# A causal attention block: first stage reordered, output transposes a phase later, causal mask of the row maxima added by VectorE

## Chip, cores and metric

One core of a Trainium2 chip runs the whole program. The metric is the device time of one execution in microseconds (us), as the median of several runs. The engines are TensorE (PE in the profile, its weight loads PEld), VectorE (DVE), ScalarE (ACT), GpSimd (POOL) and SyncE (SP), which here issues the DMAs.

## The reference

Four batches of 1024 rows of 1024 values, fp32. Attention with 16 heads of 64 and a feed-forward product run side by side on the same normalised rows, and the result is `x + attention + feed-forward`:

```python
xn = (x - mean) / sqrt(var + 1e-5)               # per row, x is (4, 1024, 1024)
q, k, v = split(xn @ W_qkv.T + b_qkv)            # 16 heads of 64
scores = where(causal, -inf, q @ k.T * 64**-0.5)
attn = softmax(scores) @ v                       # heads joined
a = attn @ W_out.T + b_out
q1, q2 = fp8(xn * scale), fp8(input2 * scale1)   # rounded to float8_e4m3fn
f = (q1 / scale) @ (q2 / scale1)
return x + a + f
```

## The kernel before

Every large product in fp32 accuracy is done in three f16 passes: each operand is split into a high half (ScalarE rounds it to f16) and a low half (VectorE takes the remainder), and `split_product` (lines 786 to 791) sums high x high, high x low and low x high into one PSUM bank. A 128 x 512 output tile over 1024 values is thus 24 matmuls. Operands need their contraction dimension on the partitions, so x and the weights are transposed on TensorE in tiles of four 128 x 128 blocks (`transposed`, line 772) before they are split. The scale factors of the halves are powers of two that come from the largest weight, the largest row norms and the largest biases, found once in the first stage; these maxima over partitions are taken by a reduction on GpSimd.

The order of all work is one list written out by hand, `PROG = whole()`. Each engine walks the list and carries out its own part of each entry; semaphores join them. So an entry's place in the list sets its place in the queue of each engine that it uses, SyncE's DMAs included. The list has these stages.

1. `first_values()` (lines 174 to 225), once. It takes the maximum of W_v (`rv`), the row statistics and normalisation of the eight x tiles of batch 0 (`xs` on VectorE with one power on GpSimd; `xf` transposes and splits a tile), the sums of squares of the other weights on ScalarE (`sq`), the reductions over partitions and the scale factors (`g1`, `g1s`, `g2`, `g2s`), the split of W_v (`sv`) and of the 24 tiles of the other weights (`w`, stored to HBM by `wst`). In 17 units it does the 16 value products of batch 0 (`v`) and, from unit 9 on, the 8 projections of the first two pairs of heads (`proj`), and from unit 12 on it normalises batch 1's x.
2. For each batch b eight phases, one for each pair of heads, `phase(g)` (lines 95 to 166). A phase has 18 slots, 9 units for each head. Each slot has one row-maximum unit of the next pair (`max`, lines 856 to 876: products into a work bank, the causal mask added by a matmul at line 873, the reduction at line 1241), one score unit of this pair (`st`, lines 897 to 902), a quarter of a projection of the pair after the next (`proj`, 6 matmuls), and at fixed slots the probability-times-value products (`pv`, lines 921 to 925), their division (`pvo`), the transposes of the pair's output (`ot`, line 934) and their split (`otl`, line 1280). The row maxima are negated (`mneg`, line 1249), transposed (`mt`, line 881) and stored by a DMA (`ml`) into the rows that the score products add. After each full projection ScalarE and VectorE copy it out of PSUM (`pe`, line 1233 on VectorE). `beside` spreads the fp8 quantisation of x and input2 over the phases, on GpSimd.
3. `outputs(b)`: 16 units of the output projection (`out`, 24 matmuls each), and for batches 0 to 2 the feed-forward units (`ffn`, 8 matmuls each). In the last batch the `ffn` units are fillers of the last two phases. `xql` loads the quantised x for them, on SyncE's queue; `yl` loads the rows of x that are added to the output.
4. `values(b + 1)` (lines 228 to 246): 16 value products, and among them the eight x tiles of the batch after that: `xl` loads, `xs` normalises, `xf` transposes and splits one unit later, `xsw` stores.

PSUM has eight banks: two work banks (`short_bank`, line 302: maxima, their transposes, `ffn` of batches 0 to 2, the last `ot` of a batch), two long banks (projections, values, outputs, other `ot`), three score banks (scores; in the first and value stages the transposes) and one for `pv`. An `ot` takes the long bank that no projection is filling then.

The places in the code: on TensorE `xf`, `sv` and `w` begin near line 793, `mt` is at lines 877 to 881, `ot` at 928 to 935, `out` at 936 to 949; on ScalarE the rounding of x is at 964 to 973, `sq` at 974 to 981; on VectorE the remainder is at 1064 to 1072, `xs` at 1100 to 1113, `g1` to `g2s` at 1114 to 1163, `max` at 1235 to 1244, `otl` at 1275 to 1281; on GpSimd the masks are at 1294, `xs` at 1300 to 1305, `g1` and `g2` at 1308 to 1312. On VectorE the normalisation of a tile is one `tensor_scalar` over 128 x 1024 behind two statistics instructions and two small ones.

## Time and profile before

| | |
|---|---|
| median of 3 runs (lowest to highest) | 2539.73 us (2537.08 to 2545.58) |
| the profiled execution: its time, its span | 2542.48 us, 2540.7 us |
| TensorE busy, share of the span | 2269.0 us, 89% |
| TensorE weight loads | 1244.0 us, 49% |
| VectorE | 1362.0 us, 54% |
| ScalarE | 1024.1 us, 40% |
| GpSimd | 636.8 us, 25% |
| mean granted TensorE clock (1 is 2.4 GHz) | 0.962 |
| the end of the span, the largest shares by line | L789 (split products) 49%, L869 5%, L899 4%, L897 4% |

How to read it: L789 is line 789 of the kernel. A row of the timeline is a run of like instructions on one engine: its start in us from the start of the span, its length, the engine, line and operation, the names of output and inputs, and in brackets how long the engine was idle before and what ended that wait ("issue" is time in which it waited for nothing that the profile shows). A row of the groups has the count, busy time in all, the mean duration of one in ns, and the idle time just before them. Matmuls are pipelined, so the duration of one is longer than the pitch at which they start: 24 matmuls of 128 x 512 take some 5.2 us at the full clock though each is shown with 381 ns.

### The profile page before, as it was taken

To read this page: it belongs to the slowest core of one execution; us is meant where nothing else is said; L and a number is where in the kernel's file an instruction comes from. 1 tells how busy PE (TensorE), PEld (TensorE's weight loads), DVE (VectorE), ACT (ScalarE), POOL (GpSimd) and SP (SyncE) were. 2 spreads that over 40 slices of the span, in tenths; PEclk is the share of its full clock that TensorE was granted. 3 is DMA by queue.
4 is the path that set the end of the run, shared out by engine and by line. 5 is a ranking of instruction groups with operands and counts; after the bars stand their busy time and mean duration, and the time that the engine had idled before them with its cause. 6 is when DMAs were issued, how large, how long until landed. Compare 5 with 4: busy or idle time off the path is not lost.

```text
span 2540.7 us, 43206 instructions
## 1 busy us (share of the span) xinstructions
PE 2269.0 (89%) x17729; PEld 1244.0 (49%) x17729; DVE 1362.0 (54%) x2566; ACT 1024.1 (40%) x1689; POOL 636.8 (25%) x431
## 2 busy tenths in 40 slices
PE   3678569899999999999989999999999999999699
PEld 2344235555554455555554455555554445555354
DVE  5344457777742347666742347666752227776541
ACT  2433135565530026556630026656540026656430
POOL 0000016656312003434212003434212004434300
PEclk9798679999999999999999999999999999999899
DMA  8034432223434422223434321223434202221511
GB/s 331 13 150 163 142 126 83 80 87 118 130 97 169 148 84 53 64 74 97 125 94 173 142 91 53 63 75 96 125 93 174 100 1 64 67 66 47 185 48 52
DMA packets 132327, 263.14 MB, mean 104 GB/s; under 512 B 16908, under 2 KB 66084, under 8 KB 132132
## 3 DMA queue, kind: packets, MB, share of 16 engines
q1 hardware_dynamic: 132132, 260.38, 31.4%
q8 instruction: 141, 2.31, 0.4%
q14 instruction: 54, 0.44, 0.1%
HBM read 153.11 MB, written 56.62 MB: 83 GB/s over the span
## 4 chain that ended last, share of the span: by engine, by line
PE 79%; DVE 10%; issue 4%; ACT 3%; DMA 3%; SPq 1%; POOL 1%; ACTq 0%; DVEq 0%; POOLq 0%
PE long L789 49%; PE work L869 5%; PE scores L899 4%; PE scores L897 4%; PE work L822 3%; PE pv L923 3%; PE pv L921 3%; PE pv L925 3%; DVE max_parts L1241 2%; PE scores L772 2%; DVE p_region L1264 2%; DVE qk_rows L1233 1%; PE long L822 1%; PE work L873 1%; DMA stack_region<-in_L_attn_x_dram 1%
## 5 line engine op out<-in xcount | busy, mean ns | idle before, releaser
L789 PE MATMUL long<-xs_region,wqk_region 128*128 128x512 f16 x3072 | 748.1, 381 | 9.5 <-DVE ot_region L1280 7.1
L1241 DVE TENSOR_REDUCE max_parts<-work 128x1 f32<-128x512 f32 (+3 forms) x768 | 408.6, 554 | 373.2 <-PE work L869 248.6
L1047 ACT ACTIVATE p_region<-scores,scalars 128x512 f16<-128x512 f32 x576 | 394.6, 685 | 469.1 <-PE scores L902 299.5
L789 PEld LDWEIGHTS long<-xs_region,wqk_region 128*128 128x128 f16 x3072 | 290.5, 98 | 334.5 <-issue 9.9
L1316 POOL TENSOR_TENSOR qk_stage<-qk_rows,qk_stage 128x512 f16<-128x512 f32 x128 | 147.8, 1155 | 1113.0 <-ACT qk_stage L1015 1113.0
L1264 DVE TENSOR_TENSOR p_region<-scores,p_region 128x512 f16<-128x512 f32 x576 | 392.1, 681 | 3.7 <-ACT scores L1048 3.7
L1048 ACT ACTIVATE scores<-scores,scalars 128x512 f32<-128x512 f32 x576 | 376.7, 654 | 0.0
L1006 ACT ACTIVATE v_region<-long,scalars 128x512 f16<-128x512 f32 x64 | 44.0, 688 | 606.8 <-PE long L789 606.8
L921 PE MATMUL pv<-v_region,p_region 128*128 128x65 f16 x2304 | 225.8, 193 | 3.0 <-DVE o_rows L1273 3.0
L923 PE MATMUL pv<-v_region,p_region 128*128 128x64 f16 x2304 | 226.0, 195 | 0.0
L925 PE MATMUL pv<-v_region,p_region 128*128 128x65 f16 x2304 | 225.4, 192 | 0.0
L921 PEld LDWEIGHTS pv<-v_region,p_region 128*128 128x128 f16 x2304 | 213.7, 96 | 19.5 <-issue 3.5
L923 PEld LDWEIGHTS pv<-v_region,p_region 128*128 128x128 f16 x2304 | 213.2, 97 | 14.6 <-issue 0.3
L925 PEld LDWEIGHTS pv<-v_region,p_region 128*128 128x128 f16 x2304 | 213.4, 99 | 0.0
L869 PE MATMUL work<-stack_region 128*128 128x128 f16 (+1 forms) x528 | 163.9, 338 | 24.6 <-DVE max_parts L1241 24.3
L789 PE MATMUL long<-wo_region,ot_region 128*128 128x512 f16 x768 | 176.7, 390 | 10.1 <-DVE ot_region L1280 10.1
L897 PE MATMUL scores<-stack_region 128*128 128x512 f16 (+1 forms) x528 | 173.3, 328 | 11.1 <-DMA stack_region<-max_rows 11.1
L789 PE MATMUL long<-wo_region,xs_region 128*128 128x512 f16 x768 | 179.3, 396 | 0.0
L789 PE MATMUL long<-ot_region,xs_region 128*128 128x512 f16 x768 | 177.9, 393 | 0.0
L1212 DVE SCALAR_TENSOR_TENSOR v_region<-long,scalars,v_region 128x512 f16<-128x512 f32 x64 | 48.2, 753 | 231.8 <-ACT v_region L1006 231.7
L899 PE MATMUL scores<-stack_region 66*128 66x512 f16 (+1 forms) x528 | 170.3, 330 | 0.0
L789 PE MATMUL long<-v_region,ot_region 128*128 128x512 f16 x768 | 169.8, 379 | 0.0
(158 smaller groups left out, 2908.5 us busy)
## 6 DMA issues: line engine op xcount, KB each, us to landing
...
```

The source lines that it names most:

```text
L789: ins = pe.matmul(bank[:, :], stationary(a, k), moving(b, k), start=(k == 0 and i == 0), stop=(k == n - 1 and i == 2))
L869: ins = pe.matmul(bank[:, off:off + w], QA[r][h][:, qt * T:(qt + 1) * T], KA[r][h][:, k:k + w], start=True, stop=True)
L897: pe.matmul(bank[:, off:off + w], KA[r][h][:, kb * T:(kb + 1) * T], QA[r][h][:, q0:q0 + w], start=True, stop=False)
L899: ins = pe.matmul(bank[:, off:off + w], KB[r][h][0:D + 2, kb * T:(kb + 1) * T], QB[r][h][0:D + 2, q0:q0 + w], start=False, stop=True)
L921: pe.matmul(PV[:, o:o + D + 1], P[:, pu, 0, q:q + T], V[:, kb, head, 0:D + 1], start=(kb == 0), stop=False, skip_group_check=True)
L923: pe.matmul(PV[:, o:o + D], P[:, pu, 0, q:q + T], V[:, kb, head, D + 1:2 * D + 1], start=False, stop=False, skip_group_check=True)
L925: ins = pe.matmul(PV[:, o:o + D + 1], P[:, pu, 1, q:q + T], V[:, kb, head, 0:D + 1], start=False, stop=(kb == qt), skip_group_check=True)
L1047: act.activation(P[:, u, 0, :], ST[n % 3][:, :], ACT.Exp, scale=s_("e_s"))
L1048: act.activation(ST[n % 3][:, :], ST[n % 3][:, :], ACT.Exp, scale=s_("e_s")).then_inc(st_exp, 1)
L1241: ins = v.tensor_reduce(m_part[:, h, qt, k // CH:k // CH + 1], WK[n % 2][:, off:off + w], AX.X, ALU.max)
L1264: v.tensor_tensor(P[:, u, 1, :], ST[n % 3][:, :], P[:, u, 0, :], ALU.subtract).then_inc(st_free, 1)
L1316: g.tensor_tensor(stage[:, n % 2, 1, :], qk32[:, :], stage[:, n % 2, 0, :], ALU.subtract).then_inc(pj_lo, 1)
```

## The change

1. The x tiles 0 and 1 are loaded ahead of W_v. `xs` is split into `xa` (statistics, on VectorE, with two sets of the small results) and `xn` (power and normalisation, both on GpSimd); tiles are taken two units ahead. The factor 2^10 of the normalised rows moves into the rounding and the remainder of `xf`.
2. The reduction over partitions on GpSimd goes. `gm`, `gt`, `gd`, `gb`, `gs` take its place: reduce per row, transpose on TensorE, take the maximum on VectorE and put it on a diagonal, spread it with a product of ones by that diagonal, copy it out. There are three such groups (`G_COLS`): W_v; W_q, W_k and their biases; W_out.
3. The weight tiles are loaded into the places in which they are split, 24 loads rather than 36. In the first stage the small entries (transposes, maxima, reductions) are gathered and put between the quarters of the projections, which begin one unit earlier.
4. In `values`, the statistics come ahead of the value product and `xf` right behind it, where it came one unit later.
5. The transposes of the first half of a pair's output move from slot 17 to slots 2 (`ot`) and 3 (`otl`) of the next phase, but for the last pair of a batch. The transposed maxima (`mt`, `ml`) come one slot later.
6. The first `out` unit of a batch waits for the last pair's transposes after seven of its eight pairs; before, it did so at its start.
7. In the last batch, half of the quantised x loads from slot 12 of phase 5, the other half from slot 2 of phase 6; `ffn` units stand at every other slot from slot 4.
8. The mask matmuls of the row maxima go. `mask_future` becomes 128 x 512, zero but in its last 128 columns. The parts of a row-maximum unit that touch the diagonal are read by one `tensor_tensor_reduce`, which adds the mask, writes the sum back to PSUM and takes the maximum; the other parts stay with `tensor_reduce`.

The diff, cut to its core:

```diff
-            s = 10 + 26 * n // OUT_UNITS
+            s = 4 + 2 * n
...
-            out += [("xql", b, 0), ("xql", b, 1)] + [("yb", b, n) for n in range(OUT_UNITS)]
+        if s == 12 and p == 5 and b == B - 1:
+            out.append(("xql", b, 0))
+        if s == 2 and p == 6 and b == B - 1:
+            out += [("xql", b, 1)] + [("yb", b, n) for n in range(OUT_UNITS)]
         if s == NU:
             out.append(("mneg", g + 1, 0))
-        if s == 1 and p > 0:
+        if s == 2 and p > 0:
             out.append(("mt", g, 1))
-        if s == NU + 1 and g + 1 < G:
+        if s == NU + 2 and g + 1 < G:
             out.append(("mt", g + 1, 0))
...
+        if s == 2 and p > 0:
+            out.append(("ot", g - 1, 0))
         if s == 3 and p > 0:
-            out.append(("pvo", g - 1, 1, 1))
+            out += [("otl", g - 1, 0), ("pvo", g - 1, 1, 1)]
...
-        if s == 17:
+        if s == 17 and p == PAIRS - 1:
             out += [("ot", g, 0), ("otl", g, 0)]
...
+    out = [("xa", 0), ("xn", 0), ("xa", 1), ("xn", 1), ("rv", 0), ("rv", 1), ("xf", 0), ("rv", 2), ("rv", 3), ("xf", 1)]
+    out += [("rv", i) for i in range(4, NT)] + [("gm", 0), ("gt", 0), ("gd", 0), ("gb", 0), ("gs", 0)]
+    out += [("sv", i) for i in range(4)] + [("wvs", 0)]
+    sums = {0: (0, 2), 1: (2, 5), 2: (5, 8), 3: (8, 11), 4: (11, 14), 5: (14, 16), 13: (16, 20), 14: (20, 24)}
+    split = {7: (0, 2), 8: (2, 4), 9: (4, 7), 10: (7, 10), 11: (10, 13), 12: (13, 16), 15: (16, 19), 16: (19, 24)}
+    later = {11: (0, 1), 12: (1, 3), 13: (3, 5), 14: (5, 7), 15: (7, 8)}
...
+            out += [("xa", i + 2), ("xn", i + 2)]
+            small.append([("xf", i + 2)])
...
         if i < 2 * NT:
             out.append(("v", 0, t, c))
...
+        if 3 <= i < 7:
+            small.append([("sv", i + 1)] + [("wvs", 1), ("kb", 0), ("kb", 1)] * (i == 6))
+        small.append([("sq", j) for j in range(*sums.get(i, (0, 0)))])
         if i == 6:
-            out += [("sv", 6), ("sv", 7), ("wvs", 1), ("g2s",), ("kb", 0), ("kb", 1)]
...
+        if i == 15:
+            small.insert(0, [("gm", 2), ("gt", 2), ("gd", 2), ("gb", 2), ("gs", 2)])
+        if 13 <= i < 16:
+            small += [[("max", 0, j // NU, j % NU) for j in range(6 * (i - 13) + 2 * k, 6 * (i - 13) + 2 * k + 2)]
+                      for k in range(3)]
...
+            small.append([("xf", NT + k), ("xsw", NT + k)] + [("xl", NT + k + 2)] * (k + 2 < NT)
+                         + [("xa", NT + k + 1), ("xn", NT + k + 1)] * (k + 1 < NT))
...
+        if i >= NT and i < 2 * NT:
+            g, n = divmod(i - NT, 4)
+            for s in range(SEGS):
+                share = -(-len(small) // (SEGS + 1 - s))
+                for part in small[:share]:
+                    out += part
+                small = small[share:]
+                out.append(("proj", g, n, s))
+            out += proj_tail(g, n)
+        for part in small:
+            out += part
+        if i == 2 * NT:
...
+        if i in at:
+            out += [("xa", at[i]), ("xn", at[i])]
...
-        if i - 1 in at:
-            k = at[i - 1]
+        if i in at:
+            k = at[i]
             out += [("xf", k), ("xsw", k)]
             if k % NT + 2 < NT:
                 out.append(("xl", k + 2))
-        if i in at:
-            out.append(("xs", at[i]))
     return out
...
-    return (x[0] in ("max", "mt") or x[0] == "ffn" and x[1] < B - 1
+    return (x[0] in ("max", "mt", "gt", "gb") or x[0] == "ffn" and x[1] < B - 1
...
+        maskw = small("mask_future", [T, CH], bf16)
+        maskb = maskw[:, CH - T:CH]
...
+            for k in range(2):
+                sp.dma_start(x_row(k), x_t[k, :, :]).then_inc(x0_dma[k], 16)
...
-                    q_stored(sp, (b + 1) * NT)
+                    q_stored(sp, b * NT + 4 * c + 4)
...
-                        acc_formed(sp, ("proj", G - 1, 3))
-                        sp.wait_ge(q_sum, B * NT)
+                        acc_formed(sp, ("proj", G - 1, 1))
+                        sp.wait_ge(q_sum, b * NT + 4)
...
-                        if k <= qt * T < k + w:
-                            d = off + qt * T - k
-                            ins = pe.matmul(bank[:, d:d + T], identb[:, :], maskb[:, :],
-                                            start=False, stop=True, skip_group_check=True)
                         off += w
                     ins.then_inc(wrk_full, 1)
+                elif kind == "gt":
+                    i, = at
+                    n = len(G_COLS[i])
+                    bank = wrk_bank(("gt", i))
+                    pe.wait_ge(max_ready, i + 1)
+                    pe.transpose(bank[0:n, 0:T], s_(f"m{i}", n), ident[:, :]).then_inc(wrk_full, 1)
+                elif kind == "gb":
+                    i, = at
+                    n = len(G_COLS[i])
+                    bank = wrk_bank(("gb", i))
+                    pe.wait_ge(diag_ready, i + 1)
+                    pe.matmul(bank[:, 0:n], ones[0:n, :], diag[0:n, 0:n], start=True, stop=True).then_inc(wrk_full, 1)
                 elif kind == "mt":
                     g, h = at
...
-                        freed(pe, ("ot", g, 0))
-                    elif n == 4:
-                        freed(pe, ("ot", g, 1))
...
+                    bank = acc_bank(("out", b, n))
+                    for lo, hi in ((0, PAIRS - 1), (PAIRS - 1, PAIRS)):
+                        if hi == PAIRS and n in (0, 4):
+                            freed(pe, ("ot", g, n // 4))
+                        ins = split_product(bank, PAIRS, lambda l, k: OT[:, l, k, t * T:(t + 1) * T],
+                                            lambda l, k: WO[half][:, :, l, k, :], lo, hi)
+                    ins.then_inc(acc_full, 1)
...
-                if factor is None:
-                    v.tensor_tensor(lo, src, hi, ALU.subtract).then_inc(pro_free, 1)
-                else:
-                    v.scalar_tensor_tensor(out=lo, in0=src, scalar=factor, in1=hi,
-                                           op0=ALU.mult, op1=ALU.subtract).then_inc(pro_free, 1)
+                v.scalar_tensor_tensor(out=lo, in0=src, scalar=factor, in1=hi,
...
+                    if k >= 2:
+                        v.wait_ge(xn_ready, k - 1)
...
-                        ins = v.tensor_reduce(m_part[:, h, qt, k // CH:k // CH + 1],
-                                              WK[n % 2][:, off:off + w], AX.X, ALU.max)
+                        part, best = WK[n % 2][:, off:off + w], m_part[:, h, qt, k // CH:k // CH + 1]
+                        if k + w == (qt + 1) * T:
+                            ins = v.tensor_tensor_reduce(part, part, maskw[:, CH - w:CH], 1.0, 2 * NEG, ALU.add, ALU.max, best)
+                        else:
+                            ins = v.tensor_reduce(best, part, AX.X, ALU.max)
...
+                if kind == "xn":
...
+                    me.step(g.tensor_tensor(s_("rstd"), s_(f"var{k % 2}"), s_("half"), ALU.pow))
+                    g.tensor_scalar(x_row(k), x_row(k), s_(f"mv{k % 2}", 2)[:, 0:1], s_("rstd"), ALU.subtract, ALU.mult)\
+                     .then_inc(xn_ready, 1)
+                elif kind == "gs":
+                    i, = at
+                    if i >= 1:
+                        some = slice(0, 2) if i == 1 else slice(2, 3)
+                        g.wait_ge(sum_ready, i)
```

## Rows read from the trace of the kernel before

**Rows 1.** Busy us of PE, PEld, DVE, ACT, POOL by stretch; clock, DMA share, GB/s

```profile
51.00:157.00 106.00, 68.65 (x282) 35.70 (x281) 41.12 (x87) 41.62 (x71) 4.03 (x7) 0.79 0.15 60
...
157.00:364.00 207.00, 144.43 (x674) 75.23 (x673) 91.22 (x159) 49.60 (x82) 13.55 (x16) 0.80 0.44 155
...
364.00:760.00 396.00, 363.98 (x3460) 212.27 (x3459) 276.56 (x512) 224.48 (x366) 188.08 (x108) 0.97 0.33 97
...
943.00:1310.00 367.00, 345.49 (x3367) 204.01 (x3365) 252.25 (x496) 218.15 (x361) 117.74 (x73) 1.00 0.27 76
```

**Rows 2.** Timeline of the first stage; start us, us, engine, line, [idle before]

```profile
4.98 10.15 DVE L1098 TENSOR_REDUCE scalars<-stack_region 128x1 f32<-128x1024 f32 x8 [1.05 <-DMA stack_region<-in_L_attn_W_qkv_dram]
...
35.41 0.59 POOL L1305 TENSOR_TENSOR scalars<-scalars 128x1 f32<-128x1 f32 x1 [8.08 <-issue]
...
50.88 6.37 PE L789 MATMUL long<-wo_region,xs_region 128*128 128x512 f16 x24
...
62.10 1.97 PE L772 MATMUL scores<-ident,v_region 128*128 128x128 f32 x8 [4.86 <-DVE v_region L1113]
...
144.35 5.34 PE L789 MATMUL long<-wo_region,xs_region 128*128 128x512 f16 x24
...
156.78 6.32 PE L789 MATMUL long<-ot_region,xs_region 128*128 128x512 f16 x24
...
363.68 2.74 PE L789 MATMUL long<-xs_region,wqk_region 128*128 128x512 f16 x6 [2.39 <-DMA wqk_region<-w_split]
```

**Rows 3.** Groups by line and shape; busy us, mean ns, idle before and releaser

```profile
L789 PE MATMUL long<-xs_region,wqk_region 128*128 128x512 f16 x3072 | 748.1, 381 | 9.5 <-DVE ot_region L1280 7.1 <-DMA wqk_region<-w_split 2.4
...
L1264 DVE TENSOR_TENSOR p_region<-scores,p_region 128x512 f16<-128x512 f32 x576 | 392.1, 681 | 3.7 <-ACT scores L1048 3.7
...
L1241 DVE TENSOR_REDUCE max_parts<-work 128x1 f32<-128x512 f32 x384 | 264.4, 689 | 305.2 <-PE work L869 248.6 <-PE work L873 52.3
...
L789 PE MATMUL long<-wo_region,ot_region 128*128 128x512 f16 x768 | 176.7, 390 | 10.1 <-DVE ot_region L1280 10.1
...
L1343 POOL TENSOR_SCALAR wo_region<-wo_region 128x1024 f32<-128x1024 f32 x32 | 33.4, 1043 | 0.0
...
L1071 DVE SCALAR_TENSOR_TENSOR wo_region<-scores,scalars,wo_region 128x512 f16<-128x512 f32 x24 | 16.9, 746 | 10.0 <-ACT wo_region L959 10.0
...
L980 ACT ACTIVATION_READ_ACCUMULATOR o_rows<-ot_region 128x1 f32 x12 | 2.3, 188 | 0.0
```

**Rows 4.** Timeline of TensorE around one phase boundary, 1077 to 1086 us

```profile
1077.07 0.22 PE L873 MATMUL work<-mask_future,identb 128*128 128x128 bf16 x1
1077.12 0.27 PE L869 MATMUL work<-wo_region 128*128 128x256 f16 x1
...
1081.77 0.63 PE L934 MATMUL long<-ident,o_rows 128*128 128x128 f32 x4 [0.94 <-DVE qk_rows L1233]
...
1085.68 0.27 PE L881 MATMUL work<-ident,max_negated 128*8 128x128 f32 x1 [1.17 <-DVE max_negated L1249]
```

**Rows 5.** Waits of TensorE, 400 to 2300 us; total us, times, longest

```profile
PE long L934 <- DVE qk_rows L1233: 41.1, 28, 4.6
PE work L881 <- DVE max_negated L1249: 24.5, 21, 1.2
...
PE work L869 <- DVE max_parts L1241: 6.4, 21, 0.3
```

**Rows 6.** Timeline where the first x tile of batch 2 arrives

```profile
868.47 0.69 ACT L1006 ACTIVATE v_region<-long,scalars 128x512 f16<-128x512 f32 x1 [4.49 <-PE long L789]
...
872.99 0.69 DVE L1107 BATCH_NORM_STATS2 scalars<-ot_region 128x6 f32<-128x512 f32 x1 [3.04 <-DMA ot_region<-in_L_attn_x_dram]
...
876.48 1.06 PE L772 MATMUL scores<-ident,ot_region 128*128 128x128 f32 x8 [2.86 <-issue]
```

**Rows 7.** Timeline of the last phases

```profile
2379.26 0.61 PE L897 MATMUL scores<-stack_region 128*128 128x512 f16 x1 [7.97 <-DMA stack_region<-max_rows]
...
2390.76 1.87 PE L822 MATMUL long<-wqk_region,xs_region 128*128 128x512 bf16 x4 [8.55 <-issue]
```

283 lines of the change are left out of this document (126 added, 157 removed).

## The prediction

> **What bounds the kernel now.** I read the busy time of each stretch first [rows 1]: it shows where TensorE has idle time that a change can give back. In the phases (364 to 760, 943 to 1310) TensorE is busy 92 to 94% of the time at or near the full 2.4 GHz, so there it is the bound and only its own instructions and its own waits are worth anything. In the first stage it is not: 69 of 106 us busy from 51 to 157, 144 of 207 from 157 to 364, at a mean granted clock of 0.79 and 0.80, so for a good part at 1.2 GHz. Second, the timeline of the first stage [rows 2]: the first product starts at 50.88 us, GpSimd stands 8 us inside "issue" after its reduction over partitions, each x tile leaves TensorE idle 4.86 us behind VectorE, and the first projection of the attention phases starts at 363.68. Third, the list of TensorE's waits [rows 5] and one phase boundary [rows 4]: what is idle in a phase is almost all three waits on VectorE (output transposes behind the bank of the last projection, the transposed maxima, one row-maximum bank). The profiled execution took 2542.48 us, 2.75 above the median 2539.73; I sum against it and take 2.75 off at the end.
>
> **First stage, up to the first product.** Now two x tiles load before W_v, and the reduction over partitions on GpSimd becomes two small TensorE steps. VectorE's queue is then the chain. It gets its first tile at about 5 us and spends 10.2 us on the eight W_v maxima [rows 2]; the statistics of two x tiles add 2 x 1.6 (two passes of 0.69 and two small steps) [rows 6], four remainders of the x split 4 x 0.75 [rows 3]: 21.4 us. About fourteen tiny steps and two round trips to TensorE I put at 4 us (estimate), then eight halves of W_v at 0.75 and one fill: 7 us. So 33 us in place of 50.88.
>
> **Units 0 to 7.** They took 50.88 to 156.78, 13.2 us a unit. The x statistics now run two tiles ahead, so the 4.86 us go. What is left on TensorE: 8 products of 24 matmuls at 5.2 us (5.34 with the last one's drain [rows 2]) = 41.5; 12 tiles of transposes at 1.06 [rows 6] to 1.97 us [rows 2] = 13 to 24; some 4 us behind the second maximum reduction and 3 behind the first two weight tiles, which nothing covers. 61 to 72; I take 66, to 99.
>
> **Units 8 to 16.** These took 156.78 to 363.68, 207 us. TensorE's work: 8 products and 8 projections of 5.2 = 83, 30 tiles of transposes near 1.0 = 30, 18 row-maximum units 4: 117. The weight splits and x tiles now lie between quarter projections, which cover their evacuations. Not covered, estimated: the first x tile of the next batch blocks VectorE while it loads (3), the second x tile of a unit follows the first by one quarter only (3 units x 3), the third reduction (3), the last five weight tiles (3), the store and reload before the first phase (2.4 [rows 2] plus 2). Together 140, to 239. Gain 363.7 - 239 = 124. Bounds: no uncovered wait at all, 33 + 61 + 117 = 211, gains 153; TensorE only as well filled as in the second half before, 70%, gives 33 + 72 + 167 = 272, gains 91.
> Twelve of the 36 raw weight loads go; loads are hidden by then, worth nothing.
>
> **Phases: what goes.** 512 mask matmuls of the row maxima go, 496 of them in phases. Their cost on TensorE is the pitch, not the duration: 1077.07 to 1077.12 and on, 0.055 us [rows 4], so 27.6 us. The transposes of a pair's first half move from slot 17 to slot 2 of the next phase, where their bank has long been emptied: their wait is 41.1 us, of which some 3 stay at each batch's last pair. The transposed maxima move one slot (2.5 us) later than the reduction they wait for: 24.5, and the 6.4 of the unit behind them [rows 5]. 38 + 24.5 + 6.4 = 69.
>
> **Phases: what comes.** VectorE must now add the mask. No row shows the instruction. Below: a two-input instruction from PSUM takes 681 ns where the reduction takes 689, so nothing, or 0.01 less per part; above: 746 for one with a scalar operand, and 188 for reading out an accumulator as ScalarE does it [rows 3], +0.25. I take +0.06: two inputs from PSUM and SBUF and one scalar start value are what the 746 ns row has, and it is the nearest in kind. The Trainium skill, VectorE: DVE Perf Modes, section "Two Vector instructions with no wait between them", says that an operation which also writes out its accumulator is two instructions; that speaks for the upper end on VectorE, and no VectorE row here shows one.
> VectorE is busy 252 of 367 us in the phases of batch 1 and 277 of 396 in batch 0 [rows 1], that is 31.5 us in each of eight phases of 46; 16 x 0.06 = 1 us hides. It bites only where no projection covers: slots 16, 17, 0 and 1. There VectorE needs about 6 us (estimate: four remainders and two whole maxima at 0.6 to 0.7, two split maxima at 0.8, one projection copy at 0.8), TensorE 8; the exponential of slot 17 waits for that copy, so TensorE still waits for a score bank some 0.4 us a phase: 8 us in 21 phases. In batch 0 GpSimd and the weight rounding load VectorE more; 1.5 us a phase, 12. The first-half transposes now stand ahead of the second projection's bank as the second-half ones stand ahead of the third's (7.1 us [rows 3]): 10. ScalarE's copy of the transposes, and VectorE's, move with them; behind them wait the pair's next probabilities. So 69 + 27.6 - 30 = 67. Bounds: nothing left, 97; +0.25 a part and each collision paid, 35.
>
> **Output stage.** The first output unit now waits for the last pair's transposes after 21 of its 24 matmuls, 4.5 us: the 10.1 us of that wait [rows 3] are hidden but for 1. Gain 9 (6 to 10).
>
> **x tiles of batches 2 and 3.** Here I expect a loss. GpSimd does the normalisation (1.04 us [rows 3], if it takes that with two per-row scalars) and the transposes come one unit earlier. The first tile lands at 872.99, its transposes now stand behind unit 1, which ends at about 868.4 [rows 6]: 872.99 + 1.6 + 0.8 + 1.05 = 876.5, so TensorE waits 8 us where it waits 2.86; again 5.6 more in the next batch. Behind VectorE's wait for the tile stands unit 1's own remainder. The other 14 tiles cost 0 to 0.3 us. In all -13. If the two scalars doubled GpSimd's time, 1.04 more on each of 16 tiles, -30; if loading comes earlier, -8.
> The Trainium skill, GPSIMD Engine Reference, section "1. Specifications", says that GpSimd's SBUF interfaces are shared with VectorE and contend when VectorE has two SBUF inputs or a two-port mode; that speaks against the move. No row of a GpSimd normalisation exists here; by that rule the loss would lie nearer 30.
>
> **Last two phases.** Before, the max rows' DMA held scores 7.97 us and the quantised x held the first feed-forward product 8.55 [rows 7]. Now half of x loads a phase earlier, past the 16 residual loads in SyncE's queue, so three feed-forward units run in the gap; but the other half's load stands in front of the max rows, waits there for the last quantised tile's store, and delays them by some 5 us. Net 9 (4 to 15).
>
> **Sum.** 124 + 67 + 9 - 13 + 9 = 196. 2542.5 - 196 - 2.75 = 2344.
>
> **Rivals.**
> A. VectorE takes the place of the waits: the new instruction costs near the upper end or more (0.25 to 0.5), the four uncovered slots stay bound by VectorE, and the phases keep some 17 of 67. For: its 6 us there is not far from TensorE's 8, and batch 0 has the heavier load. Against: it has 14 us free in a phase. 2344 + 50 = 2394.
> B. The first stage fills no better than its second half did: 91 in place of 124, 2377. For: in a unit with three weight tiles and two x tiles VectorE has ten halves at 0.75, two statistics at 1.6 and two copies, 12 of some 15 us. Against: the pieces lie between quarter projections.
> C. It fills to TensorE's own work, 211 us: 2315, and with the phases' upper bound 2285.
> D. Slower: the add-and-maximum is so dear that VectorE bounds each phase. It has 46 - 31.5 = 14.5 us; the gains elsewhere, 129, make 4 more a phase, so it decides from 18.5 / 16 = 1.2 us extra a part. At 1.5 a phase takes 31.5 + 24 = 55.5 us, 32 x 9.5 - 129 = 175 slower: 2715. The dearest 512-column row of VectorE here is 0.746, so this is unlikely.
> E. The change does not do what it says, the maxima still gating their own transposes: the 31 us of the maxima's wait stay, 2375.
>
> **Numbers.** Forecast 0.52 (2310 to 2380), A 0.16, B 0.14, C 0.09, D 0.04, E 0.05. The range 2280 to 2410 leaves out D and the far ends of A and C. A measurement of this kernel can tell about 0.3% from no change. Faster by more than that 0.94, within 0.02, slower 0.04: all cases but D, and a strip between A and D.
>
> **What would show it.** After: the first product near 33 us, the first phase projection near 239; no partition reduction on GpSimd and no 8 us of issue; no mask matmul in the row maxima; TensorE's waits for the projection copy down to the last pair's, for the negated maxima near nothing; phases near 43.7 us; the new instruction 0.75 us at 512 columns; a wait of 7 to 9 us at the first x tile of batches 2 and 3. Wrong if VectorE is over 90% busy in phases, or if x tiles on GpSimd take over 2 us.

## The result and the profile after

The changed kernel takes 2459.12 us (2457.23 to 2461.85); the kernel before, measured beside it, 2541.87. The ratio is 0.9676, with an interval of 0.9656 to 0.9697. So it is faster by 82.75 us, where 196 were forecast, and lies 49 us above the range. Stage by stage, from the two traces (a stage begins with TensorE's first product of its kind; the first stage ends here at the first score product, 360.17 us before and 291.46 after):

| stage | before | after | gain | forecast |
|---|---|---|---|---|
| up to the first product | 50.9 | 34.1 | 16.8 | 18 |
| units 0 to 7 | 105.9 | 82.3 | 23.6 | 40 |
| units 8 to 16 | 203.4 | 175.0 | 28.4 | 67 |
| phases of batch 0 | 380.7 | 370.2 | 10.5 | |
| phases of batches 1 and 2, each | 360.7 | 333.5 | 27.2 | |
| phases of batch 3 | 366.3 | 341.6 | 24.7 | |
| all phases, with the last two | | | 89.6 | 67 + 9 |
| outputs of batches 0 to 2 | 353.8 | 363.8 | -10.0 | 9 |
| values of batches 1 and 2 | 185.9 | 250.7 | -64.8 | -13 |

The gains sum to 83.6, the difference of the two spans. The phases gave more than forecast; the first stage, the outputs and the values gave some 126 us less. One forecast stands in another row here: the wait before a batch's first output product, 10.1 us in all, ends the phases in this table, and the prediction had its 9 us under the output stage. Counted as the prediction counts, the phases gave some 80 us for 76, and the outputs nothing for 9.

Busy time by stretch of the changed kernel (columns as in [rows 1]):

```profile
34.00:116.00 82.00, 58.67 (x288) 30.68 (x289) 37.41 (x82) 36.03 (x62) 26.78 (x13) 0.92 0.27 107
116.00:291.50 175.50, 131.14 (x660) 73.22 (x661) 84.38 (x168) 57.78 (x96) 44.44 (x25) 0.88 0.47 164
291.50:661.60 370.10, 340.55 (x3195) 194.70 (x3196) 277.56 (x633) 222.47 (x363) 182.91 (x103) 0.97 0.32 96
782.70:907.70 125.00, 98.15 (x450) 47.23 (x449) 35.25 (x65) 19.32 (x31) 34.74 (x16) 0.92 0.28 103
907.70:1241.40 333.70, 328.60 (x3199) 192.49 (x3198) 250.34 (x618) 215.49 (x356) 116.72 (x71) 1.00 0.29 82
```

In the phases of batch 1 (last row) TensorE is now busy 328.6 of 333.7 us. In the value stage before them (fourth row) it is busy 98 of 125, while GpSimd, which was almost idle there, is busy 35. The groups by line and shape tell why:

```profile
L1271 DVE TENSOR_REDUCE max_parts<-work 128x1 f32<-128x512 f32 x256 | 175.9, 688 | 218.0 <-PE work L868 218.0
L1336 POOL TENSOR_SCALAR ot_region<-ot_region,scalars 128x1024 f32<-128x1024 f32 x24 | 90.8, 3784 | 2.5
L1269 DVE CUSTOM_DVE_ANT_0 work<-work,mask_future 128x512 f32<-128x512 f32 x128 | 90.0, 703 | 25.0 <-PE work L868 24.7
L1269 DVE DVE_READ_ACCUMULATOR2_ANT max_parts<- 128x1 f32 x512 | 72.4, 141 | 0.0
L1375 POOL TENSOR_SCALAR wo_region<-wo_region 128x1024 f32<-128x1024 f32 x32 | 33.4, 1043 | 0.0
```

The normalisation of an x tile on GpSimd (L1336) takes 3784 ns, and the instruction by which it was priced, of the same kind and shape (L1375, the 1043 ns of [rows 3]), still takes 1043. The add-and-maximum (L1269) takes 703 ns at 512 columns and is followed by a read-out of 141.

TensorE's timeline in the first stage (columns as in [rows 2]), and below it, from GpSimd's, the normalisation that the second row waits for:

```profile
34.14 5.35 PE L789 MATMUL long<-wo_region,xs_region 128*128 128x512 f16 x24 [1.57 <-DVE wo_region L1078]
...
88.39 1.10 PE L772 MATMUL scores<-ident,v_region 128*128 128x128 f32 x8 [2.54 <-POOL v_region L1336]
...
168.06 1.12 PE L772 MATMUL scores<-ident,p_region 128*128 128x128 f32 x4 [5.50 <-DVE p_region L1078]
...
197.93 1.97 PE L772 MATMUL scores<-ident,ot_region 128*128 128x128 f32 x8 [6.44 <-POOL ot_region L1336]
```

```profile
84.55 3.78 POOL L1336 TENSOR_SCALAR v_region<-v_region,scalars 128x1024 f32<-128x1024 f32 x1
```

The first product stands at 34.14, close to the 33 forecast. From there every x tile of units 0 to 5 makes TensorE wait for GpSimd, 0.8 to 2.55 us, and three in units 8 to 16 make it wait 6.4 to 6.5.

The same in the value stage of batch 1, VectorE, GpSimd and TensorE in turn for one tile:

```profile
820.43 0.68 DVE L1117 BATCH_NORM_STATS2 scalars<-ot_region 128x6 f32<-128x512 f32 x1
```

```profile
822.23 0.56 POOL L1335 TENSOR_TENSOR scalars<-scalars 128x1 f32<-128x1 f32 x1 [9.55 <-DVE scalars L1120]
822.89 3.78 POOL L1336 TENSOR_SCALAR ot_region<-ot_region,scalars 128x1024 f32<-128x1024 f32 x1
```

```profile
803.21 1.94 PE L772 MATMUL scores<-ident,ot_region 128*128 128x128 f32 x8 [10.02 <-issue]
...
826.73 1.46 PE L772 MATMUL scores<-ident,ot_region 128*128 128x128 f32 x8 [2.54 <-POOL ot_region L1336]
```

From the statistics to the transposes are 6.3 us, and the value product that should cover them takes 5.2. The first tile, at 803.21, makes TensorE wait 10.02 us.

In the phases of batch 1 TensorE's waits (in all, times, longest, in us) are down from 23.6 us to 4.5:

```profile
PE work L868 <- DVE max_parts L1269: 2.1, 2, 1.0
PE long L943 <- DVE qk_rows L1259: 1.1, 1, 1.1
PE long L789 <- DVE ot_region L1309: 1.0, 1, 1.0
```

Those for the transposed maxima ([rows 5]: L881, now L890) are gone, and the output transposes wait once, for the batch's last pair. In batch 0, counted in the same way, they are hardly down, from 33 us to 29, of which the three largest are:

```profile
PE work L868 <- DVE max_parts L1269: 12.0, 5, 4.0
PE work L868 <- DVEq L1288: 7.9, 3, 2.8
PE long L789 <- DVE ot_region L1309: 5.0, 3, 3.1
```

In the output stage a wait has come in the place of the one removed; VectorE, GpSimd and TensorE at the first two output units of batch 0:

```profile
678.34 0.75 DVE L1231 SCALAR_TENSOR_TENSOR stack_region<-long,scalars,stack_region 128x512 f32<-128x512 f32 x1 [13.40 <-POOL stack_region L1397]
```

```profile
676.98 4.93 POOL L1397 TENSOR_TENSOR stack_region<-stack_region 128x512 f32<-128x512 f32 x4 [14.00 <-DMA stack_region<-in_L_attn_x_dram]
```

```profile
680.21 1.11 PE L943 MATMUL work<-ident,o_rows 128*128 128x128 f32 x4 [5.54 <-DVE o_rows L1302]
```

The first output product now starts early, but VectorE stands 13.4 us on the residual row that it adds to it, and the transposes of the last pair wait behind VectorE, 5.54 us.

### The profile page after: what moved, and what is told of

It reads as the page before. It is cut to its first block, busy times and chain, and to the rows that moved or that the text cites. A ratio compares the mean times of both kernels' runs of the same rounds, so it can differ in the third digit from the quotient of the medians.

```text
span 2457.1 us, 42706 instructions
## 1 busy us (share of the span) xinstructions
PE 2228.2 (91%) x17226; PEld 1211.1 (49%) x17226; DVE 1345.4 (55%) x3026; ACT 1025.7 (42%) x1689; POOL 759.7 (31%) x463
## 4 chain that ended last, share of the span: by engine, by line
PE 75%; DVE 9%; POOL 6%; issue 4%; DMA 3%; ACT 2%; SPq 1%; DVEq 0%; ACTq 0%; POOLq 0%
PE long L789 45%; PE work L868 4%; PE scores L906 4%; PE scores L908 4%; PE work L821 3%; PE pv L932 3%; PE pv L930 3%; PE pv L934 3%; POOL ot_region L1336 2%; PE scores L772 2%; DVE work L1269 1%; POOL v_region L1336 1%; DVE p_region L1293 1%; PE scores L911 1%; PE long L943 1%
## 5 line engine op out<-in xcount | busy, mean ns | idle before, releaser
L789 PEld LDWEIGHTS long<-xs_region,wqk_region 128*128 128x128 f16 x3072 | 291.0, 98 | 331.1 <-issue 16.8
L1293 DVE TENSOR_TENSOR p_region<-scores,p_region 128x512 f16<-128x512 f32 x576 | 393.7, 684 | 23.7 <-ACT scores L1058 23.6
L1271 DVE TENSOR_REDUCE max_parts<-work 128x1 f32<-128x512 f32 x256 | 175.9, 688 | 218.0 <-PE work L868 218.0
L1269 DVE CUSTOM_DVE_ANT_0 work<-work,mask_future 128x128 f32<-128x128 f32 (+3 forms) x512 | 243.4, 511 | 76.0 <-PE work L868 75.7
L789 PE MATMUL long<-wo_region,ot_region 128*128 128x512 f16 x768 | 174.1, 386 | 0.0
L868 PE MATMUL work<-stack_region 128*128 128x128 f16 (+1 forms) x528 | 151.4, 329 | 21.5 <-DVE max_parts L1269 16.2
```

What stands on the lines that cost most here:

```text
L789: ins = pe.matmul(bank[:, :], stationary(a, k), moving(b, k), start=(k == 0 and i == 0), stop=(k == n - 1 and i == 2))
L868: ins = pe.matmul(bank[:, off:off + w], QA[r][h][:, qt * T:(qt + 1) * T], KA[r][h][:, k:k + w], start=True, stop=True)
L1269: ins = v.tensor_tensor_reduce(part, part, maskw[:, CH - w:CH], 1.0, 2 * NEG, ALU.add, ALU.max, best)
L1271: ins = v.tensor_reduce(best, part, AX.X, ALU.max)
L1293: v.tensor_tensor(P[:, u, 1, :], ST[n % 3][:, :], P[:, u, 0, :], ALU.subtract).then_inc(st_free, 1)
```

## The experiments

The theory from these two profiles: the missing gain lies in three places, GpSimd's price (first stage and values), the output stage's residual rows, and VectorE's rounding in batch 0. The rivals are named in each expectation. Each kernel is the changed one with one edit, unless it says otherwise; stage times are those of the table above.

### GpSimd's price or the order

Three edits. First, the normalisation back on VectorE:

```diff
-                    g.tensor_scalar(x_row(k), x_row(k), s_(f"mv{k % 2}", 2)[:, 0:1], s_("rstd"), ALU.subtract, ALU.mult)\
+                elif kind == "xn":                       # on VectorE
+                    v.wait_ge(rstd_ready, k + 1)
+                    v.tensor_scalar(x_row(k), x_row(k), s_(f"mv{k % 2}", 2)[:, 0:1], s_("rstd"), ALU.subtract, ALU.mult)\
```

> Edit: of the changed kernel only the normalisation of an x tile goes back from GpSimd to VectorE; GpSimd keeps the power. Theory PRICE (the 3.78 us of the GpSimd normalisation, where the prediction had 1.04, cost the gains): on VectorE it takes 0.81 us as in the kernel before, the chain of a tile (statistics 1.6, power 0.6, normalisation 0.8, hops) fits behind a value product of 5.2 us, TensorE's waits of 2.5 us a tile go. Value stages of batches 1 and 2 from 125 to 95 us each, first stage from 294 to about 260: 2459 - 60 - 34 = 2365 us. Theory ORDER (the transposes right behind their product leave no time for the chain on any engine): half the waits stay, 2410 to 2430 us.

Measured: 2392.94 us (2391.61 to 2395.14), ratio to the kernel before 0.9406 (0.9378 to 0.9433). Value stages 99.4 and 98.8 us in place of 125.2 and 125.5, units 0 to 7 69.8 in place of 82.3, units 8 to 16 only 171.2 in place of 175.0. On VectorE the instruction takes 0.81 us:

```profile
L1124 DVE TENSOR_SCALAR ot_region<-ot_region,scalars 128x1024 f32<-128x1024 f32 x24 | 19.5, 813 | 15.9 <-POOL scalars L1340 15.9
```

So 66 of the missing us are GpSimd's price: 52.5 in the values, 12.5 in units 0 to 7; units 8 to 16 hardly move. There TensorE's three waits for x tiles fall from some 6.5 to 3.4 us each, but a wait for a row maximum grows from 0.75 to 6.87 and takes most of that back. ORDER falls for the value stages but for the 6 us by which each is still longer than in the kernel before; the rest that units 8 to 16 lack has another cause.

Second, the transposes one unit later:

```diff
-        if i in at:
-            k = at[i]
+        if i - 1 in at:
+            k = at[i - 1]
             out += [("xf", k), ("xsw", k)]
```

> Edit: of the changed kernel only the place of the x transposes in the value stages, one unit later, as in the kernel before; GpSimd still normalises. Theory PRICE as a latency: 4.5 us of power and normalisation hide behind one more product, the value stages of batches 1 and 2 fall from 125 to 97 us each, the first stage stays: 2459 - 56 = 2403 us. If GpSimd were short of throughput there (8 x 4.5 = 36 of 125 us, so I don't expect it), or held VectorE up: under 20 us gained, 2440 or more.

Measured: 2406.93 us (2402.91 to 2410.15). Value stages 97.3 and 97.5 us, the rest as before the edit. So the price does harm as a latency: with one more product between, the same 3.78 us cost only the 4 to 5 us by which the stages are longer than in the kernel before (93.5 and 92.4).

Third, constants for the per-row scalars:

```diff
-... s_(f"mv{k % 2}", 2)[:, 0:1], s_("rstd"), ALU.subtract, ALU.mult)
+... 0.0, 1.0, ALU.subtract, ALU.mult)
```

> Edit: of the changed kernel only the two scalars of the GpSimd normalisation, per-row mean and reciprocal deviation, become the constants 0 and 1; so this kernel leaves the normalisation of x out. It tells why one instruction takes 3.78 us where another GpSimd tensor_scalar of the same shape takes 1.04. Theory OPERANDS (two per-row scalars make it dear): 1.04 us, and the time falls as it does with the normalisation on VectorE, to about 2370 us. Theory SHARED (GpSimd waits for a port, or reads in place slowly): it stays near 3.8 us, and the time at 2459.

Measured: 2457.38 us (2452.06 to 2460.1). The group of the changed instruction:

```profile
L1336 POOL TENSOR_SCALAR ot_region<-ot_region 128x1024 f32<-128x1024 f32 x24 | 87.2, 3634 | 2.1
```

3.63 us with constants: OPERANDS falls. The two operands that are read per row are worth 0.15 us. What SHARED expected, near 3.8 us and 2459, came; whether for its reason, the next run decides.

### Why the instruction is dear

```diff
+                    if k % 4 == 0:
+                        g.tensor_scalar(x_row(k), x_row(k), 1.0, 1.0, ALU.mult, ALU.mult).then_inc(xn_ready, 1)
+                    elif k % 4 == 1:
+                        g.tensor_scalar(x_row(k), x_row(k), 1.0, 0.0, ALU.mult, ALU.add).then_inc(xn_ready, 1)
+                    elif k % 4 == 2:
+                        g.tensor_scalar(x_row(k), x_row(k), s_("rstd"), s_("rstd"), ALU.mult, ALU.mult).then_inc(xn_ready, 1)
+                    else:
+                        g.tensor_scalar(x_row(k), x_row(k), s_("rstd"), s_(f"mv{k % 2}", 2)[:, 0:1], ALU.mult, ALU.add)\
```

> Edit: of the changed kernel only the GpSimd instruction that normalises an x tile, in four forms by the tile's number: two constants with multiply and multiply; two constants with multiply and add; two per-row scalars with multiply and multiply; two per-row scalars with multiply and add. So this kernel leaves the normalisation out. With two constants and subtract and multiply it took 3.63 us, with two per-row scalars 3.78, and another GpSimd instruction with two constants and multiply and multiply takes 1.04. Theory OPERATION (subtract or add as an operation is dear, whatever the operands): 1.04 to 1.2 us in the first and third form, 3.6 to 3.8 in the second and fourth. Theory PLACE (the x tile's place, read and written at the same place, makes it dear): 3.6 to 3.8 us in all four.

Measured: 2394.55 us, a single time. The four forms, in the order of the edit L1337, L1339, L1341, L1343:

```profile
L1343 POOL TENSOR_SCALAR ot_region<-ot_region,scalars 128x1024 f32<-128x1024 f32 x6 | 7.2, 1199 | 0.7
L1341 POOL TENSOR_SCALAR ot_region<-ot_region,scalars 128x1024 f32<-128x1024 f32 x6 | 7.2, 1198 | 0.7
L1339 POOL TENSOR_SCALAR ot_region<-ot_region 128x1024 f32<-128x1024 f32 x6 | 6.3, 1048 | 0.5
L1337 POOL TENSOR_SCALAR ot_region<-ot_region 128x1024 f32<-128x1024 f32 x6 | 6.3, 1047 | 0.5
```

PLACE falls, since these read and write the same tiles, and with it what SHARED said of the port and of reading in place. OPERATION was half right: addition is as cheap as multiplication, only the form with the subtraction is dear. The kernel that computes the same values without it:

```diff
+                    me.step(v.tensor_scalar(s_(f"mv{k % 2}", 2)[:, 0:1], s_(f"mv{k % 2}", 2)[:, 0:1], -1.0, None, ALU.mult))
...
-... s_(f"mv{k % 2}", 2)[:, 0:1], s_("rstd"), ALU.subtract, ALU.mult)
+... s_(f"mv{k % 2}", 2)[:, 0:1], s_("rstd"), ALU.add, ALU.mult)
```

> Edit: of the changed kernel only the sign of the mean: VectorE negates it in one more small instruction, and GpSimd's normalisation adds it where it subtracted it, so the same values come out. Theory SUBTRACT (the subtraction alone makes the GpSimd instruction 3.78 us; with two per-row scalars, multiply and add took 1.20): 1.20 us, values of batches 1 and 2 at 100.5 us as in the run with four forms, units 0 to 7 at 67 to 69 us: 2459 - 14 - 50 = 2395 us. If only forms with multiply first are fast: 3.8 us and 2459.

Measured: 2398.4 us (2396.71 to 2401.59), the instruction 1199 ns. Values 103.9 and 101.8, units 0 to 7 70.3. SUBTRACT holds.

### The output stage

```diff
-        if s == 16 and p == 7 and b + 1 < B:
-            out.append(("w2q", b))
...
-        out += [("bl", b)] + [("yl", b, n) for n in range(4)] + [("yb", b, n) for n in range(4)]
+        out += [("bl", b)] + [("yl", b, n) for n in range(4)] + [("w2q", b)] + [("yb", b, n) for n in range(4)]
```

> Edit: of the changed kernel only the load of the quantised second weight (2 MB) of batches 0 to 2, from ahead of the residual rows' loads to behind the first four of them. Theory QUEUE (the first output unit's residual row lands 10 us after its issue behind those 2 MB, VectorE stands 13 us on it, and the last pair's output transposes wait 5.5 us behind VectorE): the wait of 5.5 us goes to under 1 in three batches: 2459 - 14 = 2445 us. Rival LATER (the feed-forward products then wait for the weight instead, or the rows come no earlier): within 4 us of 2459.

Measured: 2438.09 us (2430.24 to 2441.69). Output stages 113.9, 113.5 and 113.9 us in place of 121.0 to 121.5. VectorE and TensorE at the place shown above:

```profile
679.60 0.75 DVE L1229 SCALAR_TENSOR_TENSOR stack_region<-long,scalars,stack_region 128x512 f32<-128x512 f32 x1 [8.13 <-POOL stack_region L1395]
```

```profile
681.47 0.66 PE L941 MATMUL work<-ident,o_rows 128*128 128x128 f32 x4 [0.27 <-DVE o_rows L1300]
```

TensorE's wait falls from 5.54 to 0.27 us. QUEUE holds, and is worth more than expected, 22 us in three stages for 14: beside the wait of 5.3 us, TensorE's busy time in the stage of batch 0 falls from 115.5 to 113.7 us, at a granted clock of 1.00 for 0.97. With it the stages are 3 to 6 us shorter than in the kernel before, 12.5 in all.

### The three parts in the phases, each undone

```diff
+                        if k <= qt * T < k + w:
+                            d = off + qt * T - k
+                            ins = pe.matmul(bank[:, d:d + T], identb[:, :], maskb,
+                                            start=False, stop=True, skip_group_check=True)
```

> Edit: of the changed kernel only part 8 undone: the causal mask of the row maxima is added by 512 matmuls on TensorE again, and all parts go through the plain reduction. Theory PITCH (the masks cost their pitch, 0.055 us each, and VectorE's dearer instruction hides): 2459 + 28 = 2487 us. Rival VECTOR (the read-out of 0.14 us after each of 512 instructions, 72 us of VectorE in all, holds TensorE up, above all in batch 0): part of the 28 comes back, 2470 us or less.

Measured: 2477.79 us (2475.2 to 2481.16), 19 more. Busy time in the phases of batch 1, this kernel and then the changed one:

```profile
910.41:1248.71 338.30, 334.85 (x3323) 199.49 (x3322) 247.25 (x490) 215.87 (x356) 116.81 (x71) 1.00 0.28 81
```

```profile
907.91:1241.38 333.47, 328.37 (x3197) 192.32 (x3195) 250.32 (x618) 215.46 (x356) 116.72 (x71) 1.00 0.29 82
```

The masks cost TensorE 6.5 us a batch, 0.052 each over 124, as forecast (0.055). The add-and-maximum costs VectorE 3.1 us over 128, 0.024 each, where 0.06 was forecast: an instruction that starts at 380.41 for 0.43 us has its read-out at 380.76, and the next one starts at 380.76 too. But the phases lose 4.8 us in batches 1 and 2, not 6.5: TensorE is idle 5.1 us a batch without the masks and 3.5 with them. In batch 0 they lose 0.2; there it is idle 29.6 us without and 24.4 with them, and VectorE is what it waits for. The time lies between the two theories, and each is right in part: the pitch is as PITCH has it, and some of it comes back as VECTOR has it. Some 4 of the 19 us, and as many in each of the next two runs, lie in stages that the edit does not touch. A single trace of batch 0 says little by itself, since kernels that leave these phases alone take 369 to 374 us for them.

```diff
-        if s == 17 and p == PAIRS - 1:
+        if s == 17:
             out += [("ot", g, 0), ("otl", g, 0)]
```

> Edit: of the changed kernel only part of part 5 undone: the output transposes of a pair's first half are back in slot 17 of their own phase, the transposed maxima stay a slot later. Theory WAIT (the transposes wait there for the bank of the last projection): 9.7 us come back in each of batches 1 to 3 and up to 17 in batch 0, 2459 + 38 = 2497 us. Rival MOVED (in batch 0 the wait was that for VectorE's rounding, which only shows at another place): 9.7 in each of three batches and under 6 in batch 0, 2459 + 32 = 2491 us.

Measured: 2488.99 us (2487.14 to 2489.71), 30 more: 8.7 us in batches 1 and 2, 4.2 in batch 3, 3.7 in batch 0. MOVED holds. In batch 0 this kernel's waits for the projection's copy are back, 21.0 us for 1.1, but those of the row maxima fell from 19.9 to 4.1.

```diff
-        if s == 2 and p > 0:
+        if s == 1 and p > 0:
             out.append(("mt", g, 1))
-        if s == NU + 2 and g + 1 < G:
+        if s == NU + 1 and g + 1 < G:
```

(and `ml` likewise)

> Edit: of the changed kernel only the transposed maxima back to slots 1 and 10, one slot earlier; the output transposes stay moved. Theory SLOT (each waits 1.2 us for the reduction that it needs, 7 to 8 in a batch of the kernel before): 2459 + 27 = 2486 us. Rival CHAIN (with the transposes of the output gone from slot 17, VectorE is ahead there and the reduction is done earlier): under 12 us, 2471 us.

Measured: 2503.17 us (2500.12 to 2506.24), 44 more: 16.2 us in batches 1 and 2, 6.0 in batch 3, 1.9 in batch 0. Its waits in the phases of batch 1:

```profile
PE work L890 <- DVE max_negated L1278: 10.0, 7, 1.4
PE work L868 <- DVE max_parts L1269: 5.0, 9, 1.0
```

Both theories were too low. The wait for the negated maxima is back, and a second one comes behind it: the next row-maximum unit, which has to wait for a bank that VectorE empties late. CHAIN falls.

### VectorE's rounding in batch 0

In batch 0 VectorE rounds x and input2 for the quantisation, and GpSimd adds beside it. VectorE and GpSimd in the changed kernel:

```profile
312.05 1.40 DVE L1071 TENSOR_SCALAR wo_region<-wo_region 128x1024 uint32<-128x1024 uint32 x1
313.48 2.72 DVE L1072 TENSOR_SCALAR wo_region<-wo_region 128x1024 f32<-128x1024 f32 x1
```

```profile
310.54 2.36 POOL L1382 TENSOR_TENSOR ot_region<-ot_region 128x1024 f32<-128x1024 f32 x1
312.97 2.68 POOL L1383 TENSOR_TENSOR ot_region<-ot_region 128x1024 f32<-128x1024 f32 x1
```

Each VectorE instruction ends 0.55 us after a GpSimd instruction does (313.45 and 312.90, 316.20 and 315.65); where GpSimd is idle they take 0.69. At 387.56 TensorE waits 3.97 us for a row maximum behind such a pair. The first edit puts GpSimd's additions earlier:

```diff
-            put(s, ("qs", b, t), *[("wr", t)] * (b == 0))
+            put(s, *[("wr", t)] * (b == 0), ("qs", b, t))
```

> Edit: of the changed kernel only the order of two GpSimd entries in the phases of batch 0: the rounding of the weight (two additions, 4.7 us) ahead of the sum of x's halves, not behind it, so that VectorE's rounding of x, two fp32 instructions of 1024 columns, no longer runs beside it. Theory BURST (VectorE's two instructions take 1.6 + 2.7 us beside a GpSimd addition and 0.7 + 0.7 else, and TensorE waits behind them for its row maxima in batch 0): they take 0.7 + 0.7, TensorE's waits in the phases of batch 0 fall from 33 to about 13 us: 2440 us. Rival PLACE (it is the slots 15 and 1 in which they stand, not their length): the waits fall by under 6 us, 2454 us.

Measured: 2479.42 us (2476.99 to 2481.76), 20 more, all in the phases of batch 0 (391.1 us). VectorE at the second tile:

```profile
349.32 0.69 DVE L1071 TENSOR_SCALAR wo_region<-wo_region 128x1024 uint32<-128x1024 uint32 x1 [5.49 <-ACT wo_region L1030]
350.05 0.69 DVE L1072 TENSOR_SCALAR wo_region<-wo_region 128x1024 f32<-128x1024 f32 x1
```

The two instructions are short, but VectorE stands 5.49 us for ScalarE, since the sum of x came late. The expectation missed that; it decided nothing between the theories. The second edit keeps the order and lets GpSimd wait:

```diff
                     g.wait_ge(w2_m, t + 1)
+                    g.wait_ge(q_m, t + 1)
```

> Edit: of the changed kernel only that in batch 0 GpSimd's rounding of a weight tile waits until VectorE has rounded the x tile of the same step; the order of the entries stays. So VectorE's two instructions find GpSimd idle, as in the run with the order changed, but the x sum is not late. Theory BURST: the two instructions take 0.7 + 0.7 us and VectorE waits under 1 us for them, the phases of batch 0 fall from 370 to about 350 us: 2439 us. Rival PLACE (any work of VectorE at the slots 15 and 1 costs TensorE its length, and GpSimd's later work delays the projections' copies): the phases of batch 0 stay above 362 us: 2452 us or more.

Measured: 2449.3 us (2448.5 to 2450.95), 10 less; phases of batch 0 361.3 us. The instructions take 0.69 us throughout. BURST holds for the length, but only half of what it promised came, and the time is just below the 2452 that PLACE asked for. Of the other half 6.5 us went into a new wait, seen on TensorE:

```profile
440.69 0.61 PE L868 MATMUL work<-stack_region 128*128 128x512 f16 x1 [6.46 <-DVEq L1288]
```

There VectorE stands 7.27 us for the next weight tile, whose load is issued only when GpSimd has rounded the one before, which it now does later. The phases of batch 0 stay 28 us longer than those of batch 1; what else makes them so was not tried.

### Together, and units 8 to 16

> Edit: the changed kernel with four of the edits together: normalisation of x on VectorE; x transposes one unit later in the value stages; the second weight's load behind four residual rows; GpSimd's weight rounding behind VectorE's x rounding in batch 0. If the four causes are separate places: first stage -16 as measured for the first edit alone, value stages of batches 1 and 2 at 93 to 95 us in place of 125 (-62), output stages -22, phases of batch 0 -18: 2459 - 118 = 2341 us. If GpSimd's price was the one cause of all delay in the value stages, so that the later place brings nothing more with VectorE: 2341 + 10 = 2351 us.

Measured: 2346.48 us (2345.3 to 2346.81), ratio 0.9218 (0.9203 to 0.9234). Values 92.2 and 92.1, outputs 113.8, 113.5 and 113.9, phases of batch 0 361.0, units 0 to 7 68.5, units 8 to 16 176.8. The median lies midway between the two expectations. The stages decide: values at 92 us, where either edit alone left 97 to 99, say that the later place brings more beside the cheap normalisation, and outputs and phases of batch 0 gain what they gained alone. The first stage gains 12 us, where the first edit alone brought 17.

The same with the addition on GpSimd in place of VectorE:

> Edit: the combined kernel (2346 us), with the normalisation on GpSimd as an addition of the negated mean in place of VectorE. Theory: with one more product between, the value stages hide either engine: 92 us as with VectorE; in the first stage GpSimd at 1.2 us and VectorE at 0.8 differ by 0.4 a tile, and VectorE doesn't stand on the power: within 5 us of 2346. If VectorE's wait for GpSimd's power was what the combined kernel still lost in units 8 to 16 (176.8 us): 2336 us.

Measured: 2351.2 us (2346.28 to 2353.72), within the 5 us expected: either engine will do. Values 94.7 and 95.1, not the 92 expected. Units 8 to 16 173.7. Two edits on top of it ask why these stay. First the statistics of a unit's first x tile (`xa`, `xn`) go from the end of the unit before to the start of their own:

```diff
+        if i in later:
+            out += [("xa", NT + later[i][0]), ("xn", NT + later[i][0])]
```

> Edit: the combined kernel with GpSimd's addition, and in units 11 to 15 of the first stage the statistics of a unit's first x tile stand at the start of that unit, not at the end of the unit before, right behind the tile's load. Theory LOADS (units 8 to 16 stayed at 171 to 177 us whatever the normalisation took, because VectorE stands 8 to 9 us on the tile's load and the remainders and maxima behind it): VectorE's two waits of 8 to 9 us for x tiles go, TensorE's waits in units 8 to 16 fall from 36 to about 22 us, the units to 158 us: 12 to 17 us less than the run without this edit, about 2331 us. Rival CHAIN (the second tile of each unit, and the weight tiles at the end, set the waits): less than 5 us.

Measured: 2347.45 us (2343.51 to 2350.72), units 8 to 16 174.1: no effect there, LOADS falls as it was put. VectorE still stands 9.24 us on the first tile, because the tile itself is late; VectorE, then SyncE's queue:

```profile
150.37 0.69 DVE L1117 BATCH_NORM_STATS2 scalars<-ot_region 128x6 f32<-128x512 f32 x1 [9.24 <-DMA ot_region<-in_L_attn_x_dram]
```

```profile
145.09 1.49 SPq L617 DMA_DIRECT2D stack_region<-qk_stage  x1
146.62 1.09 SPq L744 DMA_DIRECT2D ot_region<-in_L_attn_x_dram  x2
```

The load is issued at 146.62, right behind the last copy of a projection. Second, the load ahead of those copies:

```diff
-            small.append([("xl", NT), ("xl", NT + 1)])
+            small[2] += [("xl", NT), ("xl", NT + 1)]
```

> Edit: the run before (statistics at the unit's start, 2347 us), with the first two x loads of the first stage ahead of the third weight store and the four copies of a projection in SyncE's queue, not behind them. In that run VectorE stood 9.2 us on the first of these tiles, whose load was issued only after the copies. Theory QUEUE OF SyncE (the load's place there makes the tile late): the load is issued 7 us earlier, VectorE's wait falls from 9.2 to about 2 us, TensorE's wait of 6.3 us behind it to under 1: 2341 us. Rival CHAIN (a weight tile's remainder or the maxima are late anyway): within 3 us of 2347.

Measured: 2341.75 us (2338.89 to 2343.26), ratio 0.921 (0.9184 to 0.9235), the lowest median here; the interval overlaps those of the three runs before it, so it is the stage that shows the gain. The load is issued at 140.27, VectorE waits 3.10 us, and units 8 to 16 take 164.8:

```profile
140.27 1.25 SPq L744 DMA_DIRECT2D ot_region<-in_L_attn_x_dram  x2
```

```profile
145.91 0.69 DVE L1117 BATCH_NORM_STATS2 scalars<-ot_region 128x6 f32<-128x512 f32 x1 [3.10 <-DMA ot_region<-in_L_attn_x_dram]
...
185.74 0.69 DVE L1117 BATCH_NORM_STATS2 scalars<-ot_region 128x6 f32<-128x512 f32 x1 [8.27 <-DMA ot_region<-in_L_attn_x_dram]
```

SyncE's queue was the cause of the first wait. The second row is a later x tile, which VectorE still stands on for 8.27 us; TensorE waits 4.75 us for a row maximum behind it. No run moved that load.

## Why the prediction missed

The measured time is 115 us above the forecast. The step that cost most is "GpSimd does the normalisation", priced at 1.04 us: it takes 3.78, and the kernel that only adds where this one subtracts, at 1.20, is 61 us faster. Two more failed: in units 8 to 16 the 117 us of TensorE's work and 23 of waits came out as 131 and 44, and in the output stage the prediction did not ask what is late next.

**First product.** 34.14 for 33: the chain through VectorE's queue was read rightly, and so was the end of GpSimd's 8 us of issue.

**Units 0 to 7.** Forecast 66, measured 82.3. The step that failed is "so the 4.86 us go": up to 2.55 us a tile stay. With the normalisation cheap the units take 67 to 71 us, so the one mis-sized term is GpSimd's: 3.78 us for 1.04.

**Units 8 to 16.** Forecast 67 us of gain, measured 28.4. Two terms were short. TensorE's own work was put at 117 us, from products at the full clock, 5.2 us; it is 131 at a mean granted clock of 0.88, and 131 x 0.88 = 115, so the amount of work was right and the clock was not. And the uncovered waits were put at 23; they are 44. By what ended them these are 19.4 us for the second x tiles (9 in the sum), 5.5 for the first (3), 6 for weight tiles (3), 6 for row maxima and their transposes (nothing in the sum), and the rest as forecast. Of the difference of 39 us the runs explain 13 at most: 1 to 4 by GpSimd's price, 9 by SyncE's queue, which the prediction looked past when it put the wait for the first x tile at 3 us. The kernel with both mended still waits 35 us there; that rest is not settled.

**Phases.** The mechanism was right. Mask matmuls 0.052 us for 0.055, add-and-maximum +0.024 for +0.06, both waits gone in batches 1 and 2. The residual of 30 us was too large there: these batches give 27.2 us each, 2.7 of them the wait before the first output product, and the other 24.5 are all of a quarter of the upper bound of 97. In batch 0 the step that failed is "their wait is 41.1 us": 17 of it lay in batch 0 of the kernel before, 9.6 in batch 1:

```profile
PE long L934 <- DVE qk_rows L1233: 17.0, 8, 4.6
```

There the transposes stood not only behind the bank of the projection but behind VectorE's rounding, which took up to 4.0 us beside GpSimd and now takes up to 4.4. Moved, they left that wait to the row maxima. The sum had some 15 us for batch 0 (29 of masks and waits, less its 12 and a quarter of the 10); 10.5 came, and 2.7 of these are the wait before the first output product.

**Output stage.** Forecast +9, measured -10. The step that hides the 10.1 us of that wait held (the table has them in the phases), but what is late next was not asked. It was VectorE's residual row, behind a load of 2 MB. VectorE stood on that row before as well, 14.12 us until 755.40, but TensorE had reached the last transposes only then, since its first output product had itself waited; now it is there 5.5 us too early. VectorE and TensorE in the kernel before:

```profile
755.40 0.75 DVE L1205 SCALAR_TENSOR_TENSOR stack_region<-long,scalars,stack_region 128x512 f32<-128x512 f32 x1 [14.12 <-POOL stack_region L1365]
```

```profile
757.27 0.66 PE L934 MATMUL work<-ident,o_rows 128*128 128x128 f32 x4 [0.93 <-DVE o_rows L1273]
```

With that load moved the gain came.

**x tiles of batches 2 and 3.** Forecast -13, bound -30, measured -64.8. The sign and the place were right, and the wait at the first tile (10.02 for 7 to 9). The price was taken from a GpSimd instruction of the same shape, with multiplication only, and the bound was twice that; neither had a row with a subtraction. With 2.7 us more on each of 16 tiles the forecast's own sum gives -13 - 44 = -57. The measured loss is made otherwise: TensorE waits 26.9 us a stage where it waited 2.9, 48 in all, and the rest is a term that the sum did not have, the clock. The stage in the kernel before (columns as in [rows 1]):

```profile
857.91:951.38 93.47, 90.61 (x454) 44.90 (x453) 42.06 (x81) 18.56 (x32) 4.38 (x8) 1.00 0.38 137
```

TensorE was busy 90.6 us at a granted clock of 1.00 and is now busy 98 at 0.92 for the same products, 15 us more in two stages. With the normalisation on VectorE the two stages are 12.3 us longer than before, so the 13 for the new order fits. The prediction named the sign by which to see the price, "if x tiles on GpSimd take over 2 us".

**Last two phases.** Forecast 9. The two phases take 92.2 us where they took 97.9; the 5.7 us less fall short of the 8.4 that the same phases give in batches 1 and 2, where they load no quantised x, so little or nothing of the 9 came. The two waits named, 16.5 us before, are 11.4 now. The feared delay of the max rows came (5.40 us), and a load that the prediction did not count, the second weight's, now holds the first feed-forward unit:

```profile
2290.99 3.60 PE L821 MATMUL long<-wqk_region,xs_region 128*128 128x512 bf16 x8 [5.98 <-DMA wqk_region<-w_quantised]
...
2309.18 0.61 PE L906 MATMUL scores<-stack_region 128*128 128x512 f16 x1 [5.40 <-DMA stack_region<-max_rows]
```

**The rivals.** A, D and E did not occur: VectorE is busy 250 of 333 us in the phases of batch 1, and no transposed maximum waits there. B, the first stage filled less, did, and further than its 91 us: 68.8. None of them held an instruction with a wrong price on GpSimd; that was only a bound, and too narrow.

That the last kernel of the experiments, at 2342 us, lies by the forecast of 2344 is luck: its first stage gains 92 us for 124, its phases and outputs together 110 for 85.
